# Attention on one core: probabilities moved between partitions in pairs of tiles, and loads and splits placed anew

**Profiler page.** One profiled execution on the slowest core, in us unless ns is written; L12 is line 12 of the kernel. 1 busy time (PEld: TensorE's weight loads), 2 busy tenths in 40 slices (PEclk: granted clock), 3 DMA queues, 4 the chain that ended last, 5 costly groups with the idle time before them and its releaser, 6 DMA issues.

```text
span 711.5 us, 11765 instructions
## 1 busy us (share of the span) xinstructions
PE 703.1 (99%) x3097; PEld 580.0 (82%) x3097; DVE 526.8 (74%) x908; ACT 367.2 (52%) x770; POOL 334.8 (47%) x262
## 2 busy tenths in 40 slices
PE   9979999999999999999999999999999999999998
PEld 6768888888888888888888888888888888888887
DVE  7768777677767776777778777767777777787675
ACT  6646455445545554554455455545554554555441
POOL 3665544445454355444454543554436545445520
PEclk9999999999999999999999999999999999999999
DMA  8999999999999999999999999999999999999834
GB/s 277 320 328 341 347 280 302 305 290 311 306 309 301 282 297 318 292 311 300 298 302 298 309 292 300 310 289 311 279 308 330 291 297 277 313 323 300 265 97 180
DMA packets 116247, 209.64 MB, mean 295 GB/s; under 512 B 12924, under 2 KB 78844, under 8 KB 100232
## 3 DMA queue, kind: packets, MB, share of 16 engines
q1 hardware_dynamic: 116232, 209.47, 95.8%
HBM read 142.30 MB, written 33.55 MB: 247 GB/s over the span
## 4 chain that ended last, share of the span: by engine, by line
PE 93%; SPq 3%; DMA 3%; issue 0%; POOL 0%; DVE 0%; ACT 0%; POOLq 0%
PE ps_o L623 47%; PE ps_s L623 46%; DMA pb_sb<-p_sb 2%; SPq L192 2%; DMA q_sb<-in_x_first 1%; SPq L161 1%; POOL q_sb L335 0%; SPq L250 0%; SPq L253 0%; DVE ps_pT L523 0%; SPq L200 0%; ACT q_hi L376 0%; SPq L275 0%; DVE k_lo L482 0%; ACT k_hi L389 0%
## 5 line engine op out<-in xcount | busy, mean ns | idle before, releaser
L342 POOL TENSOR_TENSOR v_lo<-v_sb,v_hi 128x512 fp32r<-128x512 f32 x128 | 168.9, 1321 | 234.7 <-ACT v_hi L399 234.7
L414 ACT ACTIVATE p_sb<-ps_s,negmax 128x512 f32<-128x512 f32 x128 | 87.9, 687 | 311.1 <-DVE negmax L507 311.1
L335 POOL TENSOR_TENSOR q_sb<-q_sb,bias 128x512 f32<-128x512 f32 x126 | 169.4, 1346 | 119.0 <-DMA q_sb<-in_x_t 109.0
L507 DVE TENSOR_REDUCE negmax<-ps_s 128x1 f32<-128x512 f32 x128 | 88.3, 690 | 142.5 <-PE ps_s L623 142.5
L623 PE MATMUL ps_o<-v_hi,pT_hi 128*128 128x512 f32 x512 | 136.6, 389 | 2.6 <-issue 2.6
L623 PE MATMUL ps_s<-k_lo,q_hi 128*128 128x512 f32 x512 | 137.7, 390 | 1.1 <-DVE k_lo L482 1.1
L623 PE MATMUL ps_s<-k_hi,q_hi 128*128 128x512 f32 x512 | 137.7, 390 | 0.4 <-ACT q_hi L376 0.2
L623 PE MATMUL ps_s<-k_hi,q_lo 128*128 128x512 f32 x512 | 137.6, 390 | 0.2 <-DVE q_lo L482 0.2
L623 PE MATMUL ps_o<-v_hi,pT_lo 128*128 128x512 f32 x512 | 136.5, 388 | 0.0
L623 PE MATMUL ps_o<-v_lo,pT_hi 128*128 128x512 f32 x512 | 136.5, 389 | 0.0
L623 PEld LDWEIGHTS ps_o<-v_hi,pT_hi 128*128 128x128 f32 x512 | 95.8, 188 | 22.9 <-issue 3.0
(11 more groups left out here) (41 smaller groups left out, 297.5 us busy)
## 6 DMA issues: line engine op xcount, KB each, us to landing
v_sb<-in_fside SPq DMA_DIRECT2D x32, 1024.0 KB, 9.3
pb_sb<-p_sb SPq DMA_DIRECT2D x512, 64.0 KB, 5.2
x_sb<-in_x SPq DMA_DIRECT2D x32, 1024.0 KB, 8.5
out<-o_sb SPq DMA_DIRECT2D x127, 256.0 KB, 8.9
k_sb<-in_fside_t SPq DMA_DIRECT2D x31, 1024.0 KB, 9.2
q_sb<-in_x_t SPq DMA_DIRECT2D x30, 1024.0 KB, 9.2
bias<-in_embed_rows SPq DMA_DIRECT2D x30, 256.0 KB, 8.0
q_sb<-in_x_first SPq DMA_DIRECT2D x4, 256.0 KB, 4.7
```

The costliest lines, as they stand in the source:

```text
L335: pool.tensor_tensor(tile, tile, rows, ALU.add).then_inc(q_ready, 1)
L342: pool.tensor_tensor(v_lo[:, half, n, :], v_sb[:, half, n, :], v_hi[:, half, n, :].bitcast(F32), ALU.subtract).then_inc(vlo_done, 1)
L414: act.activation(p_sb[:, c % 4, :], ps_s[c % 4][:, :], ACT.Exp, bias=negmax[:, c % 4:c % 4 + 1], accum_out=rowsum[:, c % 4:c % 4 + 1]).the ...
L507: dve.reduce_max(negmax[:, c % 4:c % 4 + 1], ps_s[c % 4][:, :], axis=AX.X, negate=True).then_inc(max_done, 1)
```

**Old kernel.**

| what | value |
|---|---|
| time, median of 3 runs (lowest, highest) | 713.22 us (713.03, 713.27) |
| the profiled execution: its time, its span | 713.34 us, 711.5 us |
| TensorE (PE) busy | 703.1 us, 99% |
| VectorE (DVE), ScalarE (ACT), GpSimd (POOL) busy | 74%, 52%, 47% |
| granted clock of TensorE | 1.00 throughout, 0.99 in the last stretch |
| PE busy within 36 to 50 us | 10.25 of 14 us |
| PE busy within 50 to 700 us | the whole of it |
| DMA, mean over the span | 295 GB/s |
| packets under 2 KB | 78,844 of 116,247 |
| one product of twelve matmuls in the chain of waits | 2.72 us |
| moves pb_sb<-p_sb | 512 issues of 64 KB, median 5.2 us from issue to landing |
| loads of 1 MB (keys, queries, values) | median 9.2 to 9.3 us from issue to landing |

**Computes.**

```python
x = x + attention(x, f, f, embed, stage)      # x, f: 32 x 512 x 512, float32

def attention(query, key, value, embed, stage):
    q = query + embed[stage][..., None]       # one row of the embedding per batch
    attn = softmax(einsum('bsd,btd->bst', q, key))
    return einsum('bst,btd->bsd', attn, value)
```

**Patch.** From tile 6 on, p_sb and pb_sb hold two tiles side by side, and the four DMAs that move them are issued once for two tiles, after the exponential of the second; each packet has 1 KB instead of 512 B. Tiles 0 to 5 are still moved one by one. The loads are issued two behind each pair: values of the next batch and keys (and bias) of the batch after it in phase 1, queries and the residual input in phase 3. In the opening the order of the moves and loads is written anew. The high and low parts of keys and values are made later than before, and VectorE's order within a step is changed. The numbers of buffers, the arithmetic, and the count of matmuls stay as they were. For scores of tile 8 the product with the low keys comes last but one.

```diff
-LEAD_K_HI, LEAD_K_LO = 5, 4
-LEAD_BIAS, LEAD_Q_HI, LEAD_Q_LO = 4, 3, 2
-LEAD_V_HI, LEAD_V_LO = 2, 1
+LEAD_BIAS, LEAD_Q_HI, LEAD_Q_LO = 3, 2, 2
 LAG_SUM, LAG_PT, LAG_O, LAG_STORE = 1, 2, 3, 4
 UNROLL = 8
-FIRST = 11
+FIRST = 13
+SINGLE = 6
...
-    p_sb = sb("p_sb", [P, 4, S])
-    pb_sb = sb("pb_sb", [P, 4, C, P])
+    p_sb = sb("p_sb", [P, 2, C, 2, P])
+    pb_sb = sb("pb_sb", [P, 2, C, 2, P])
...
+            def move_first_probabilities(c):
+                for a in QUADRANTS:
+                    sp.dma_start(pb_sb[Q * a:Q * a + Q, c // 2 % 2, :, c % 2, :], p_sb[:, c // 2 % 2, a, c % 2, :]
+                                 ).then_inc(first_moved[c], 16)
             def move_probabilities(m, c):
-                if exists(m, c):
+                if c % 2 == 1 and exists(m, c):
+                    pair = c // 2 % 2
                     for a in QUADRANTS:
-                        sp.dma_start(pb_sb[Q * a:Q * a + Q, c % 4, :, :], p_sb[:, c % 4, P * a:P * a + P]
-                                     ).then_inc(moved[c % 4], 16)
+                        sp.dma_start(pb_sb[Q * a:Q * a + Q, pair, :, :, :].rearrange("p r t s -> p r (t s)"),
+                                     p_sb[:, pair, a, :, :].rearrange("p t s -> p (t s)")).then_inc(moved[pair], 16)
...
                 b, phase = c // C, c % C
-                if phase == 0 and exists(m, c + 2 * C):
-                    load(sp, k_sb[:, b % 2, :, :], f_t, b + 2, m, k_loaded[b % 2])
-                if phase == 1 and exists(m, c):
-                    load(sp, x_sb[:, b % 2, :, :], x_p, b, m, x_loaded[b % 2])
+                if phase == 1 and exists(m, c + C):
+                    load_values(m, b + 1)
                 if phase == 1 and exists(m, c + 2 * C):
+                    load_keys(m, b + 2)
                     load_bias(m, b + 2)
-                if phase == 2 and exists(m, c + 2 * C):
-                    load(sp, q_sb[:, b % 2, :, :, :].rearrange("p j n s -> p j (n s)"), x_t_rows, b + 2, m,
-                         q_loaded[b % 2])
                 if phase == 3 and exists(m, c + 2 * C):
-                    load(sp, v_sb[:, b % 2, :, :], f_p, b + 2, m, v_loaded[b % 2])
+                    load_queries(m, b + 2)
+                if phase == 3 and exists(m, c + C):
+                    load_residual(m, b + 1)
...
-                if exists(m, c):
+                if c % 2 == 1 and exists(m, c):
...
             load(sp, v_sb[:, 1, :, :], f_p, 1, 0, v_loaded[1])
             sp.wait_ge(klo_done, C)
-            load(sp, k_sb[:, 0, :, :], f_t, 2, 0, k_loaded[0])
-            sp.wait_ge(qlo_done, C)
-            load(sp, q_sb[:, 0, :, :, :].rearrange("p j n s -> p j (n s)"), x_t_rows, 2, 0, q_loaded[0])
+            load_keys(0, 2)
+            sp.wait_ge(pT_done, 1)
+            sp.wait_ge(exp_done, 5)
+            move_first_probabilities(4)
             sp.wait_ge(q_ready, C - FIRST_Q)
             load_bias(0, 2)
-            sp.wait_ge(pT_done, 1)
-            sp.wait_ge(exp_done, 5)
-            move_probabilities(0, 4)
+            sp.wait_ge(qlo_done, C)
+            sp.dma_start(q_sb[:, 0, 0, :, :], x_t[2, :, 0, :, :]).then_inc(third_q_loaded, 16)
+            sp.wait_ge(out_done, 1)
+            sp.wait_ge(pT_done, 2)
+            sp.wait_ge(exp_done, 6)
+            move_first_probabilities(5)
+            store(0, 0)
+            sp.dma_start(q_sb[:, 0, 1:, :, :].rearrange("p j n s -> p j (n s)"), x_t_rows[2, :, 1:, :]
+                         ).then_inc(q_loaded[0], 16)
+            load_residual(0, 1)
+            sp.wait_ge(out_done, 2)
+            store(0, 1)
+            sp.wait_ge(out_done, 3)
+            store(0, 2)
             sp.wait_ge(vlo_done, C)
-            load(sp, v_sb[:, 0, :, :], f_p, 2, 0, v_loaded[0])
-            sp.wait_ge(out_done, 1)
-            store(0, 0)
+            sp.wait_ge(pT_done, 4)
+            sp.wait_ge(exp_done, 8)
+            move_probabilities(0, 7)
+            load_values(0, 2)
...
             def step(m, c):
-                low_values(m, c + LEAD_V_LO)
+                if c % C < 2:
+                    low_values(m, c + c % C)
+                    low_values(m, c + c % C + 1)
...
-                act.activation(p_sb[:, c % 4, :], ps_s[c % 4][:, :], ACT.Exp, bias=negmax[:, c % 4:c % 4 + 1],
+                act.activation(p_sb[:, c // 2 % 2, :, c % 2, :], ps_s[c % 4][:, :].rearrange("p (a s) -> p a s", s=P),
+                               ACT.Exp, bias=negmax[:, c % 4:c % 4 + 1],
                                accum_out=rowsum[:, c % 4:c % 4 + 1]).then_inc(exp_done, 1)
             def step(m, c):
                 exponentials(m, c)
+                high_queries(m, c + LEAD_Q_HI)
+                if c % C in (1, 2):
+                    high_keys(m, c + 2 + c % C)
+                    high_keys(m, c + 3 + c % C)
                 high_probabilities(m, c - LAG_PT)
-                high_keys(m, c + LEAD_K_HI)
-                high_queries(m, c + LEAD_Q_HI)
-                high_values(m, c + LEAD_V_HI)
+                if c % C < 2:
+                    high_values(m, c + c % C)
+                    high_values(m, c + c % C + 1)
...
-                wait(dve, moved[c % 4], m, 128, 64 * (c // 4 + 1))
+                if opening(m, c, SINGLE - 1):
+                    dve.wait_ge(first_moved[c], 64)
+                else:
+                    wait(dve, moved[c // 2 % 2], m, 128, 64 * ((c // 2 - 1) // 2))
                 wait(dve, plo_done, m, 8, c - 1)
                 dve.transpose(ps_pT[c % 2][:, :, :].rearrange("p c (j r) -> p r c j", r=C),
-                              pb_sb[:, c % 4, :, :].rearrange("p r (c u) -> p r c u", u=Q)).then_inc(pT_done, 1)
+                              pb_sb[:, c // 2 % 2, :, c % 2, :].rearrange("p r (c u) -> p r c u", u=Q)).then_inc(pT_done, 1)
...
                 maximum(m, c)
+                if c % C > 0:
+                    low_keys(m, c + C - 1)
+                if c % C == C - 1:
+                    low_keys(m, c + C)
+                low_queries(m, c + LEAD_Q_LO)
                 transpose_probabilities(m, c - LAG_PT)
-                low_keys(m, c + LEAD_K_LO)
-                low_probabilities(m, c - LAG_PT)
-                low_queries(m, c + LEAD_Q_LO)
                 inverse(m, c - LAG_SUM)
                 result(m, c - LAG_O)
+                low_probabilities(m, c - LAG_PT)
...
-                order = HH + LH + HL
+                order = HH + HL + LH if opening(m, c, 2 * C) and c == 2 * C else HH + LH + HL
```

More of the change, by code:

```diff
@@ L28 @@
 FIRST_K = 1
-OPENING = 6
-OPENING_SP = 5
+OPENING_ACT, OPENING_DVE, OPENING_POOL = 7, 8, 6
+OPENING_SP = 13
 OPENING_PE = 5
@@ L108, in attention @@
     second_q_loaded = sem("second_q_loaded")
+    third_q_loaded = sem("third_q_loaded")
     first_q_loaded = [sem(f"first_q_loaded{n}") for n in range(C)]
@@ L125, in attention @@
     exp_done = sem("exp_done")
-    moved = [sem(f"moved{n}") for n in range(4)]
+    first_moved = [sem(f"first_moved{n}") for n in range(SINGLE)]
+    moved = [sem(f"moved{n}") for n in range(2)]
     pT_done = sem("pT_done")
@@ L206, in load_bias, with load_values, load_residual, load_keys @@
                 sp.dma_start(bias[:, b % 2, :, :], embed_rows[bass.ds(row, 1), :, :]).then_inc(bias_loaded[b % 2], 16)
+            def load_values(m, b):
+                load(sp, v_sb[:, b % 2, :, :], f_p, b, m, v_loaded[b % 2])
+            def load_residual(m, b):
+                load(sp, x_sb[:, b % 2, :, :], x_p, b, m, x_loaded[b % 2])
+            def load_keys(m, b):
+                load(sp, k_sb[:, b % 2, :, :], f_t, b, m, k_loaded[b % 2])
+            def load_queries(m, b):
+                load(sp, q_sb[:, b % 2, :, :, :].rearrange("p j n s -> p j (n s)"), x_t_rows, b, m, q_loaded[b % 2])
             def load_batch(m, c):
                 b, phase = c // C, c % C
-                if phase == 0 and exists(m, c + 2 * C):
-                    load(sp, k_sb[:, b % 2, :, :], f_t, b + 2, m, k_loaded[b % 2])
-                if phase == 1 and exists(m, c):
-                    load(sp, x_sb[:, b % 2, :, :], x_p, b, m, x_loaded[b % 2])
+                if phase == 1 and exists(m, c + C):
+                    load_values(m, b + 1)
                 if phase == 1 and exists(m, c + 2 * C):
+                    load_keys(m, b + 2)
                     load_bias(m, b + 2)
-                if phase == 2 and exists(m, c + 2 * C):
-                    load(sp, q_sb[:, b % 2, :, :, :].rearrange("p j n s -> p j (n s)"), x_t_rows, b + 2, m,
-                         q_loaded[b % 2])
                 if phase == 3 and exists(m, c + 2 * C):
-                    load(sp, v_sb[:, b % 2, :, :], f_p, b + 2, m, v_loaded[b % 2])
+                    load_queries(m, b + 2)
+                if phase == 3 and exists(m, c + C):
+                    load_residual(m, b + 1)
             def step(m, c):
@@ L226, in step @@
                 pT_before, exp_now, out_now = count(m, c - 3), count(m, c + 1), count(m, c - LAG_STORE + 1)
```

(113 more changed lines are left out.)

**Effect.** The edit cost 23.1% of the run time.

The kernel after takes 879.3 us (median of 5 runs, 874.48 to 880.2) against 713.22 us: the ratio is 1.231, with a 95% interval of 1.229 to 1.234. It is slower by 166 us.

What follows compares the result with a forecast made beforehand. The prediction took TensorE, busy 99% of the span, to bound the kernel, so only the two ends could move the time: 713.2 - 4.1 (opening) + 2.8 (end) = 711.9 us, range 710.8 to 714.2.

Steps and rivals of the forecast that it cites:

- The steady middle: Middle: a pair's first tile now waits for the second exponential, with some 5 us for landing; no stall expected.
- The strongest rival: Middle: pairs land later than about 5 us, stalling each first tile some 0.1 us; 6 us, 718 us; slower: chance 0.21.
- The budget of about 5 us: Middle: some 5 us left for a pair to land, from last issue (about 354) to values (360.20), less 1.3 us.
- The opening: From 39.24 to 50.10 us: changed moves of tiles 4 and 5 give back about 4.1 of 4.5 us lost.
- The end: Tile 126 cannot hide its move's wait, 2.0 us lost; tile 127's later low part costs about 0.8 us; together 2.8 us.

**Why the prediction was wrong.**

**The steady middle: wrong, and the whole result.** The prediction said that none of the 128 steady steps would stall, since the landing of the pairs was the only wait that it costed there; the later splits and the new orders of the engines it put at nothing, without a reason. The main cause of the measured slowdown is a ring of waits inside one step. In the kernel after, ScalarE makes the high values at the end of its step, and GpSimd their low parts in the same step, ahead of the bias of a coming tile. ScalarE's next high queries need that bias, and VectorE's transpose and so ScalarE's next high values stand behind the high queries. One turn takes 8.34 us, a step 5.44 us; it happens in two steps of each batch, and a batch takes 27.3 us instead of 21.76 us. With GpSimd's bias alone put ahead of the low values the kernel took 736.8 us instead of 879.3 us; with the order kept and the low values made one step later, 735.9 us in one run. In the kernel before, GpSimd's low values also stood ahead of the bias, but their high parts had been made one step earlier, so nothing went round. The diff showed it: the leads of the high values and of the low values were 2 and 1, a step apart, and the new code gives both the same lead, so that one step makes both. The prediction did not ask what the in-order queue behind a moved instruction waits for.

**A second chain in the same step: not foreseen.** VectorE's low keys of phase 1 hang on ScalarE's high keys of the same step, and the transpose stood behind them. With the low keys moved behind the result, in the kernel with the bias first, the time went from 736.8 to 721.3 us and TensorE had no gap from 100 to 690 us. The low keys taken out of the chain were also slow ones, 0.92 to 1.08 us instead of 0.68 beside GpSimd's work; what the place and the slowness were each worth is not shown. This kernel is called the one with both chains cut below.

**The clock: not foreseen.** After some of the new gaps the granted clock was 0.50; over the whole span it was 0.951, about 43 us by estimate. A batch with such a stretch took 27.65 us and one without it 26.09 us, so the ring's waits cost 4.3 us in a batch by themselves and the clock 1.6 us on top. It came back to 0.997 once the ring was cut, so it follows from the ring.

**The strongest rival: wrong reason in this kernel.** The prediction's slower case was that the first tile of a pair lands too late. In the kernel after, transposes waited 4.1 us in all for landings, and with every tile moved by itself it took 877.8 us. The budget of about 5 us against a landing of 3.4 us (2.9 to 3.6 in the middle) was read rightly. It was read for a transpose late in VectorE's step: with the transpose put right behind the maximum, VectorE waited 93.1 us for landings, once for each pair, and the kernel took 783.5 us in one run, though slow subtractions and waits for high keys had a part in that.

**The opening: right in direction, too large, and given back.** The prediction took 4.1 us off, out of 4.5 us that it put down to late moves of the probabilities. Of these 4.5 us the kernel before shows 1.10 us as a wait for low keys:

```profile
49.77 0.50 PE L623 MATMUL ps_s<-k_lo,q_hi 128*128 128x512 f32 x1 [1.10 <-DVE k_lo L482]
```

At tile 5 the kernel after was 2.3 us ahead, and 3.6 us in the kernel with both chains cut. But that kernel was 3.4 us behind at tile 13. The prediction stopped at 50 us; the load of the fourth batch's queries, issued 12 us later than before (57.6 against 45.4 us), was part of the diff and not costed. TensorE had a gap of 3.69 us behind it, and one of 7.44 us where single moves pushed the load to 62.5 us.

**The end: right mechanism, under-sized.** The prediction added 2.8 us for tile 126, whose move now waits for the exponential of tile 127. It was 6.7 us in the kernel after and 5.7 us in the one with both chains cut. The wait was 3.3 us instead of 2.0, because a 128 KB move landed in 3.3 us and not in the 2.2 us of a 64 KB one; and the lower clock and the late low part of tile 127 behind the gap cost 2.4 us in the kernel with both chains cut (3.4 us in the kernel after), not 0.8. With single moves in the kernel with both chains cut, 4.4 us of it came back, but the opening lost more and the kernel took 723.9 us.

The sum: of 166 us, putting the bias first alone took away 142.5, the low keys behind the result another 15.5, and some 8 are the two ends, of which the early gain of the opening is already taken off.

**What to carry to other kernels.**

When several in-order engines pass work to each other in a software pipeline, write for each hand-over in how many steps it is made, and follow every ring of hand-overs and queue order round; a ring whose turn takes longer than a step sets the pace, even where each engine in it is busy 40 to 60%. A lead of one step between the engine that makes something and the engine that takes it breaks such a ring, and so does putting the instruction that the ring needs ahead of the one that waits; "later is enough" is true for the last user and not for what is queued behind. If TensorE is full, a lighter DMA load can give back only what stalls at the two ends, so the risk in a change that also moves work between steps must be read first.

**What the runs showed of the hardware.**

VectorE's subtractions became slower when GpSimd ran beside them. The groups of VectorE by mean time (ns of one), in the kernel before and then in the one with the bias first:

```profile
L482 DVE TENSOR_TENSOR k_lo<-k_sb,k_hi 128x512 fp32r<-128x512 f32 x128 | 96.3, 754 | 0.1
...
L482 DVE TENSOR_TENSOR pT_lo<-ps_pT,pT_hi 128x512 fp32r<-128x512 f32 x128 | 88.3, 690 | 17.8 <-ACT pT_hi L407 9.6
```

```profile
L561 DVE TENSOR_TENSOR k_lo<-k_sb,k_hi 128x512 fp32r<-128x512 f32 x128 | 139.8, 1110 | 56.3 <-ACT k_hi L461 56.2
...
L561 DVE TENSOR_TENSOR pT_lo<-ps_pT,pT_hi 128x512 fp32r<-128x512 f32 x128 | 88.4, 690 | 2.5 <-ACT pT_hi L479 0.7
```

The low keys, with both inputs in SBUF, went from 754 to 1,110 ns on average (676 to 1,712 ns in the middle of the kernel). The order decides how many of them meet GpSimd's work: before, 34 of the 128 ran beside an instruction of GpSimd and took 992 ns, the others 668 ns; with the bias first it was 91, at 1,285 ns, and the others took 680 ns. By contrast, the low probabilities, the same operation with one input in PSUM, stayed at 690 ns. The Trainium skill, "SBUF — State Buffer", section "SBUF: two separate sides", says that a VectorE instruction with two SBUF inputs and a GpSimd instruction that reads SBUF lock each other out for a whole instruction; the rows agree, for the two-input form alone. It did not bind the kernel once the low keys stood behind the result: VectorE was still busy 564.0 us, against 526.8 us before, and TensorE had no gap in the middle. Ahead of the transpose the slow low keys were part of the chain that TensorE waited for.

The gaps of 2.16 us (until 396.69) and 3.08 us in TensorE's work in the kernel after, and of 3.69 us in the one with both chains cut, were followed by a granted clock of 0.50 for a few us, but one of 2.65 us in the kernel before was not. In the kernel after, a gap of 2.24 us until 369.06 was followed by 0.50, and an equal one until 424.45 by 1.00. The length of a gap alone did not decide it here.
